# Transposing x1n by VectorE blocks and SBUF-to-SBUF DMAs in place of TensorE

### What is the reference?

```python
x = x + _layernorm(_L0_attn_ref(_layernorm(x), ...))   # a diagonal state-space mixer
x = x + _layernorm(_L0_ffn_ref(_layernorm(x), ...))

# _L0_ffn_ref
x_prev = concatenate([zeros, x[:, :-1, :]], axis=1)    # the token before
xr = mu_r * x + (1.0 - mu_r) * x_prev
xk = mu_k * x + (1.0 - mu_k) * x_prev
r = sigmoid(einsum('btc,dc->btd', xr, W_r))
k = einsum('btc,dc->btd', xk, W_k)
out = r * einsum('btc,dc->btd', square(relu(k)), W_v)
```

### What was edited?

For tiles 1 to 14, VectorE transposes each half of x1n in place in blocks of 32 x 32, and 16 DMAs issued by SyncE move the blocks to their places in x1T. Tiles 0 and 15 keep the TensorE path. x1T loses its first column; the column of the token before is made by a small VectorE operation (`mix_col0`). Three of the four `gate` calls of a step now stand ahead of the k mix on VectorE, and the last behind it; on ScalarE the last two `u4_block` calls stand ahead of the scaling. x1n is laid out by feature chunk.

```diff
-        x1n = sb("x1n", [P, TB, DM])
-        x1T = sb("x1T", [P, CH, TILE + 1])
+        x1n = sb("x1n", [P, CH, TILE])
+        x1T = sb("x1T", [P, CH, TILE])
...
+        def by_pe(t):
+            return isinstance(t, int) and (t == 0 or t == NT - 1)
...
+            def move_x1T(t):
+                sp.wait_ge(x1n_turned, 2 * t)
+                turned = x1n[:, :, :].rearrange("p c (b k) -> p (c b) k", b=TB)
+                moved = x1T[:, :, :].rearrange("p c (b k) -> p (c b) k", b=TB)
+                for g in range(QUADS):
+                    for q in range(QUADS):
+                        sp.dma_start(moved[q * Q:(q + 1) * Q, :, g * Q:(g + 1) * Q],
+                                     turned[g * Q:(g + 1) * Q, :, q * Q:(q + 1) * Q]).then_inc(s_x1T, 16)
             def step(t, par, j, more):          # SyncE
+                if not by_pe(t):
+                    move_x1T(t)
                 if more:
                     sp.wait_ge(x1_done, 4 * t + 4)
                     load_x(par, (j + 1) * TB)
...
                 r_product(u, 2)                 # TensorE
-                t2(t, 0, more)
-                t2(t, 1, more)
+                if by_pe(t):
+                    t2(t, 0)
+                    t2(t, 1)
                 r_product(u, 3)
-                t2(t, 2, more)
-                t2(t, 3, more)
+                if by_pe(t):
+                    t2(t, 2)
+                    t2(t, 3)
...
             def scale_prev(u, for_r, c):        # ScalarE
                 if not for_r and c == 0:
-                    act.wait_ge(evac_done, 4 * u + 4)
+                    if by_pe(u):
+                        act.wait_ge(evac_done, TB if u == 0 else 2 * TB)
+                    else:
+                        act.wait_ge(s_x1T, MOVED * u)
...
-                x1T_block(t, par, 2)
-                x1T_block(t, par, 3)
+                if by_pe(t):
+                    x1T_block(t, par, 2)
+                    x1T_block(t, par, 3)
+                elif more:
+                    u4_block(u, 2)
+                    u4_block(u, 3)
                 for c in range(CH):
                     scale_prev(t, 0, c)
                 for c in range(CH):
                     mix_round(t, 0, c)
-                if more:
-                    u4_block(u, 2)
-                    u4_block(u, 3)
...
+            def turn_x1n(t, pair):              # VectorE
+                if by_pe(t):
+                    return
+                dve.wait_ge(x1n_done, 4 * t + 2 * pair + 2)
+                half = x1n[:, :, 2 * pair * P:2 * (pair + 1) * P]
+                v.transpose(half, half).then_inc(x1n_turned, 1)
...
                 ln3_stats(t, par, 3)
+                turn_x1n(t, 0)
                 x1n_block(t, par, 2)
                 x1n_block(t, par, 3)
+                turn_x1n(t, 1)
+                mix_col0(t, par, 0)
+                if more:
+                    gate(u, 0)
+                    gate(u, 1)
+                    gate(u, 2)
                 mix(t, 0, 0)
                 for c in range(CH):
                     if c < CH - 1:
                         mix(t, 0, c + 1)
                     mix_rest(t, 0, c)
-                    if more:
-                        gate(u, c)
+                if more:
+                    gate(u, 3)
```

More of the change, by code:

```diff
@@ L13 @@
 TB = TILE // P
+Q = 32
+QUADS = P // Q
+MOVED = 16 * QUADS * QUADS
 EPS = 1e-5
@@ L146, in state_space_mixer_and_channel_mixer @@
         u2_done, x1_done, x1n_done, evac_done = sem("u2_done"), sem("x1_done"), sem("x1n_done"), sem("x1T_done")
-        x1c_done = sem("x1T_col0")
+        x1c_done, col0_mixed = sem("x1T_carried"), sem("mix_col0")
+        x1n_turned, s_x1T = sem("x1n_blocks_transposed"), sem("x1T_moved")
         prev_done, mixf_done, mixhi_done, mix_split = sem("prev_scaled"), sem("mixf_done"), sem("mix_hi_done"), sem("mix_split")
@@ L173, in state_space_mixer_and_channel_mixer, with x1n_tokens @@
         V_ORDER = [2, 3, 0, 1]
+        def by_pe(t):
+            return isinstance(t, int) and (t == 0 or t == NT - 1)
+        def x1n_tokens(tb):
+            return x1n[:, :, tb * P:(tb + 1) * P]
         def gated(u, tb):
@@ L263, in att, with t1 @@
                         t1(t + 1, tb)
-            def t1(t, tb, after_t2=True):
+            def t1(t, tb, after_t1=True):
                 pe.wait_ge(xn_done, 4 * t + tb + 1)
@@ L268, in t1 @@
                     pe.wait_ge(xlo_done, 4 * t + tb - 1)
-                elif after_t2:
-                    pe.wait_ge(evac_done, 4 * (t - 2) + 3 + tb)
+                elif after_t1:
+                    pe.wait_ge(xlo_done, 4 * (t - 1) + 3 + tb)
                 for c in range(CH):
@@ L273, in t1, with t2 @@
                 mm.then_inc(t1_ready, 1)
-            def t2(t, tb, after_t1):
+            def t2(t, tb):
                 pe.wait_ge(x1n_done, 4 * t + tb + 1)
                 if tb >= 2:
-                    pe.wait_ge(evac_done, 4 * t + tb - 1)
-                elif after_t1:
-                    pe.wait_ge(xlo_done, 4 * t + 7 + tb)
+                    pe.wait_ge(evac_done, (0 if t == 0 else TB) + tb - 1)
                 else:
-                    pe.wait_ge(evac_done, 4 * t - 1 + tb)
+                    pe.wait_ge(xlo_done, (7 if t == 0 else 4 * t + 3) + tb)
                 for c in range(CH):
-                    mm = pe.transpose(tr_bank[tb % 2][:, c * P:(c + 1) * P], x1n[:, tb, c * P:(c + 1) * P], ident[:, :])
+                    mm = pe.transpose(tr_bank[tb % 2][:, c * P:(c + 1) * P], x1n[:, c, tb * P:(tb + 1) * P], ident[:, :])
                 mm.then_inc(t2_ready, 1)
@@ L318, in first @@
                 for tb in range(TB):
-                    t1(0, tb, after_t2=False)
+                    t1(0, tb, after_t1=False)
                 pe.wait_ge(s_wsplit, 2)
@@ L329, in first @@
                 att_h(0, 2)
-                t1(1, 0, after_t2=False)
-                t1(1, 1, after_t2=False)
+                t1(1, 0, after_t1=False)
+                t1(1, 1, after_t1=False)
                 att_x(0, 3)
@@ L336, in first @@
                 proj(1, (delta_done, 1), (bbar_done, 1))
-                t2(0, 0, after_t1=True)
-                t2(0, 1, after_t1=True)
+                t2(0, 0)
+                t2(0, 1)
                 pe.wait_ge(summed, 4)
                 att_x(1, 0)
-                t2(0, 2, after_t1=True)
-                t2(0, 3, after_t1=True)
+                t2(0, 2)
+                t2(0, 3)
                 att_x(1, 1)
@@ L444, in x1T_block @@
                     act.wait_ge(mixf_done, 8 * t)
[L445 to L449, removed]
+                    act.wait_ge(x1c_done, t)
+                act.wait_ge(t2_ready, (0 if t == 0 else TB) + tb + 1)
+                nc.scalar.copy(x1T[:, :, tb * P:(tb + 1) * P], psum).then_inc(evac_done, 1)
             def scale_prev(u, for_r, c):
                 if not for_r and c == 0:
-                    act.wait_ge(evac_done, 4 * u + 4)
+                    if by_pe(u):
+                        act.wait_ge(evac_done, TB if u == 0 else 2 * TB)
+                    else:
+                        act.wait_ge(s_x1T, MOVED * u)
                     act.wait_ge(mix_split, 8 * u)
@@ L456, in scale_prev @@
                     act.wait_ge(mix_split, 8 * u + c + 1)
-                nc.scalar.mul(mixf[:, c, :], x1T[:, c, 0:TILE],
+                nc.scalar.mul(mixf[:, c, 1:], x1T[:, c, 0:TILE - 1],
                               (nmu_r if for_r else nmu_k)[:, c:c + 1]).then_inc(prev_done, 1)
@@ L556, in step @@
                 sigmoid(u, 2)
-                x1T_block(t, par, 0)
-                x1T_block(t, par, 1)
+                if by_pe(t):
+                    x1T_block(t, par, 0)
+                    x1T_block(t, par, 1)
                 sigmoid(u, 3)
-                x1T_block(t, par, 2)
-                x1T_block(t, par, 3)
+                if by_pe(t):
[4 more added lines that the diff above has]
+                    u4_block(u, 3)
                 for c in range(CH):
@@ L656, in mix @@
                 dve.wait_ge(prev_done, 8 * u + 4 * for_r + c + 1)
-                v.scalar_tensor_tensor(mixf[:, c, :], x1T[:, c, 1:], mu, mixf[:, c, :], ALU.mult, ALU.add).then_inc(mixf_done, 1)
+                v.scalar_tensor_tensor(mixf[:, c, :], x1T[:, c, :], mu, mixf[:, c, :], ALU.mult, ALU.add).then_inc(mixf_done, 1)
             def mix_rest(u, for_r, c, hi=mix_hi, lo=mix_lo):
@@ L674, in ln3_stats, with mix_col0 @@
                 norm_stats(2, tb, x1[:, par, tb, :], bn3, mv3, 4 * t + tb)
+            def turn_x1n(t, pair):
+                if by_pe(t):
+                    return
+                dve.wait_ge(x1n_done, 4 * t + 2 * pair + 2)
+                half = x1n[:, :, 2 * pair * P:2 * (pair + 1) * P]
+                v.transpose(half, half).then_inc(x1n_turned, 1)
+            def mix_col0(u, par, for_r):
+                n = 2 * u + for_r
+                if for_r:
+                    dve.wait_ge(mix_split, 8 * u + 4)
```

(18 more changed lines are left out.)

### What did one profiled run look like?

The page is one execution under the profiler, slowest core; times in us unless marked ns, Lnnn a source line. Parts: engine busy times, 40 slices in busy tenths (PEclk is TensorE's granted clock), DMA queues, the critical chain, the costliest instruction groups (busy, mean ns, idle before and its releaser), DMA issues.

```text
span 957.2 us, 12735 instructions
## 1 busy us (share of the span) xinstructions
PE 918.3 (96%) x4160; PEld 744.4 (78%) x4160; DVE 772.8 (81%) x1387; ACT 549.1 (57%) x881; POOL 338.1 (35%) x532
## 2 busy tenths in 40 slices
PE   5669999999999999999999999999999999999995
PEld 4547788888888888888888888888888888888884
DVE  6879797896969879696997969789696978969673
ACT  4446574655656556575655657465565646555533
POOL 2541344423244442334433233442323444232404
PEclk9899999999999999999999999999999999999999
DMA  8010111101111011111101111110111101001002
GB/s 318 1 44 1 45 45 40 43 7 44 44 44 44 3 43 42 44 44 44 44 0 44 44 44 44 44 44 0 44 44 44 44 27 46 16 2 44 1 1 88
DMA packets 18455, 39.35 MB, mean 41 GB/s; under 512 B 896, under 2 KB 896, under 8 KB 17920
## 3 DMA queue, kind: packets, MB, share of 16 engines
q1 hardware_dynamic: 18432, 39.07, 10.9%
HBM read 22.29 MB, written 16.78 MB: 41 GB/s over the span
## 4 chain that ended last, share of the span: by engine, by line
PE 89%; DVE 6%; POOL 2%; DVEq 1%; ACT 1%; issue 1%; DMA 0%; SPq 0%; POOLq 0%; ACTq 0%
PE kr L225 12%; PE kr L224 12%; PE kr L226 12%; PE av L224 6%; PE av L225 6%; PE av L226 6%; PE zb L224 5%; PE zb L226 5%; PE zb L225 5%; PE bb L225 5%; PE bb L226 5%; PE bb L224 4%; PE tr L284 3%; PE tr L272 3%; DVEq L595 1%; DVE x1n L681 1%
## 5 line engine op out<-in xcount | busy, mean ns | idle before, releaser
L842 POOL TENSOR_TENSOR smalls<-smalls 128x2 f32<-128x2 f32 (+2 forms) x116 | 39.5, 341 | 524.1 <-DVE smalls L596 524.1
L594 DVE BATCH_NORM_STATS2 smalls<-x 128x6 f32<-128x512 f32 x192 | 130.9, 682 | 25.3 <-POOL x L866 20.2
L657 DVE SCALAR_TENSOR_TENSOR mixf<-x1T,vecs,mixf 128x512 f32<-128x512 f32 x128 | 91.6, 746 | 48.6 <-ACT mixf L457 48.6
L464 ACT CAST mix_hi<-mixf 128x512 fp32r<-128x512 f32 x124 | 71.8, 616 | 69.4 <-DVE mixf L657 69.3
L224 PE MATMUL kr<-mix_hi,wk_hi 128*128 128x512 f32 x256 | 101.7, 397 | 3.6 <-issue 3.6
L225 PE MATMUL kr<-mix_lo,wk_hi 128*128 128x512 f32 x256 | 102.7, 401 | 0.0
L226 PE MATMUL kr<-mix_hi,wk_lo 128*128 128x512 f32 x256 | 101.1, 395 | 0.0
L224 PE MATMUL kr<-wr_hi,mix_hi 128*128 128x512 f32 x240 | 98.2, 409 | 0.0
L226 PE MATMUL kr<-wr_hi,mix_lo 128*128 128x512 f32 x240 | 95.5, 398 | 0.0
L225 PE MATMUL kr<-wr_lo,mix_hi 128*128 128x512 f32 x240 | 95.4, 397 | 0.0
L662 DVE TENSOR_TENSOR mix_lo<-mixf,mix_hi 128x512 fp32r<-128x512 f32 x124 | 83.8, 679 | 14.1 <-ACT mix_hi L464 14.0
(11 more groups left out here) (176 smaller groups left out, 2373.0 us busy)
## 6 DMA issues: line engine op xcount, KB each, us to landing
x<-in_x_dram SPq DMA_DIRECT2D x15, 1024.0 KB, 5.0
out_dram<-x SPq DMA_DIRECT2D x15, 1024.0 KB, 4.3
x<-in_x_dram SPq DMA_DIRECT2D x4, 256.0 KB, 3.4
x<-in_w_d_dram SPq DMA_DIRECT2D x1, 1024.0 KB, 6.5
x<-in_w_k_dram SPq DMA_DIRECT2D x1, 1024.0 KB, 11.3
sig<-in_w_r_dram SPq DMA_DIRECT2D x1, 1024.0 KB, 13.2
mixf<-in_w_v_dram SPq DMA_DIRECT2D x1, 1024.0 KB, 15.2
out_dram<-x SPq DMA_DIRECT2D x4, 256.0 KB, 2.0
```

The source lines that it names most:

```text
L464: nc.scalar.copy(mix_hi[:, c, :], mixf[:, c, :]).then_inc(mixhi_done, 1)
L594: v.bn_stats(stats[:, kind, tb % 2, :], in_ap).then_inc(bn, 1)
L657: v.scalar_tensor_tensor(mixf[:, c, :], x1T[:, c, 1:], mu, mixf[:, c, :], ALU.mult, ALU.add).then_inc(mixf_done, 1)
```

### How fast was the old version?

| | before |
|---|---|
| median of 3 runs | 960.09 us (959.77 to 960.78) |
| profiled execution's own time (span) | 957.2 us |
| TensorE matmul busy | 918.3 us (96%) |
| VectorE busy | 772.8 us (81%) |
| ScalarE busy | 549.1 us (57%) |
| GpSimd busy | 338.1 us (35%) |
| DMA packets, all under 8 KB | 18455, 39.35 MB |
| packets under 512 B | 896 |
| mean granted TensorE clock | 0.989 of full |
| chain that ended last | PE 89%, DVE 6%, POOL 2% |

### Faster or slower?

| | before | after |
|---|---|---|
| median | 959.93 us (959.66 to 960.78, 4 runs) | 1060.02 us (1058.34 to 1060.65, 4 runs) |
| profiled span | 957.2 us | 1057.9 us |

What follows compares the result with a forecast made beforehand. TensorE, busy 96% of the span, was taken as the bound; a loop of 1.4 + 13 + 5.8 + 39.5 + about 1.5 us replaces it: 61.2 us, 3.6 more a tile, 50 over 14 tiles, 1010 us, range 942 to 1110 us.

Steps and rivals of the forecast that it cites:

- Removed: 22 us of TensorE time: On TensorE, 16 transposes a tile go: 1.6 us a tile, 22 us over 14 tiles; if nothing else bound, 938 us.
- Slower, because the moves come into the loop: Between x1n and the k product, transpose, transfers and mix form a loop longer than TensorE's 56 us; chance of slower 0.77.
- The moves, put at 13 us: Estimate for a tile's 16 transfers in the gap before the k product, giving a period of 61.2 us.
- 46 us, for packets at today's price each: On the DMA rings, a tile's 1 MB in 128 B packets, each costing 0.091 us like today's mostly 2 KB ones.
- It replaces the 56 us that TensorE needs as soon as the moves pass about 8 us: The loop from x1n through transfers, mix and k product sets the period instead of TensorE once transfers exceed about 8 us.
- the prediction's strongest way to the other side: Small packets cost near their byte share: transfers 8.2 us, loop 56.4 us, 1.2 us saved a tile, about 943 us; faster 0.20.
- The sum, 3.6 us a tile forecast: Period of the loop 61.2 us against 57.6 us for a steady tile: 3.6 us more, 50 us over 14 tiles.
- The 57.6 us: Length of a steady tile in the kernel before, taken as its period with TensorE busy 96% of the span.
- 5.8: The k mix from landing to k product: four scalings (2.57 us), four roundings and a last subtraction, 5.8 us together.
- 1.5 us were put: On VectorE, gate 3 and the next softplus now come behind the mix, adding about 1.5 us to the loop.
- 1.4 us were put: The added VectorE transpose of 128x1024 behind x1n, estimated at 1.4 us, twice a 512-column operation.
- The next x load behind the moves: The next x load queues behind the small packets and may hold VectorE's first statistics of the next tile; no size given.

### Why was the prediction right in direction and short by half?

**What set the time.** The main cause is the wait for the 16 DMAs of a tile. They are issued one behind another by one engine in 10.8 us, the scaling starts 1.5 us behind the last, and they stand on a loop through VectorE and ScalarE that has no slack: x1n, the scaling, the mix, VectorE's softplus clamp that opens the next step, the next x1n. With 1 DMA of 16 issued the kernel took 981.7 us, with all 16 it took 1060.0 us: 78 of the 100 us. The scaling came 5.7 us earlier with one DMA (6.6 us behind x1n in place of 12.3), and the mean period was 5.7 us shorter, 58.0 in place of 63.6 us.

The other 22 us are what the new order, the VectorE transposes and the first move cost together, after TensorE's saving. By the stretches of a period they are mainly VectorE's: from the clamp to x1n it took 42.4 to 42.6 us, with two transposes of 1.2 us, where the kernel before took 40.5 to 41.0, and from x1n to the next clamp 15.3 to 15.8 us where it took 15.7 to 16.1. No run leaves out the transposes alone, so this split is read and not tested.

The parts do not add: the new order alone, with TensorE's transposes, took 1022.4 us (62 more than before), the moves alone in the old order 1127.7 us (167 more), both together 1060.0 us (100 more). The three gates that were put ahead of the mix fill the wait for the DMAs. Without that wait, and with the transposes still on TensorE, they are the wait: VectorE then waited 3.6 us in each of 14 tiles for a v product that TensorE runs behind the transposes of x1n. With one DMA and no transposes on TensorE it was all but gone (0.4 us in the whole run).

**"Removed: 22 us of TensorE time": right in the count, and worth nothing.** The trace of the change has 224 matmuls fewer. TensorE's busy time did not fall with them (918.3 us before, 925.5 us in the change, where part of it ran at the lower clock; 905.5 us with one DMA, at a mean clock of 0.988), and TensorE waits for the k mix 14 times, 88.9 us before matmuls in all.

**"Slower, because the moves come into the loop": right.** 1060.0 us lies on the forecast side of 960 us and in the range of 942 to 1110 us, which is wide. All measured kernels that move a tile are slower than before. The loop itself was drawn through TensorE's k product; the measured one goes through VectorE, as running the k product at full clock changed nothing (1060.5 us).

**The moves, put at 13 us: near the measured size, by luck.** Measured are 12.3 us from the first issue to the scaling. The 13 us were picked between 8.2 us, for issue and landing, and 46 us, for packets at today's price each, and neither end had the right terms. The prediction took an issue for 0.39 us, as the store's, and left open whether packets would cost more. An issue of these moves takes 0.63 us and one starts every 0.67 us. With half the runs in each DMA the 16 issues still took 10.5 us and the kernel 1053.1 us, so it is the count of DMAs that is paid for. With the issue shared by two engines the kernel took 1026.2 us, 34 us less, as the scaling came 2.7 us sooner in a steady tile.

**"It replaces the 56 us that TensorE needs as soon as the moves pass about 8 us": this step failed.** It took the 18 us between x1n and the k product for the room. The room was on another path: on VectorE's, the scaling began 2.4 us after x1n, and in the kernel before VectorE waited for a product of TensorE once, 0.9 us, in the whole run, and for TensorE to take up the last transposes of x1n at most 0.5 us a tile. Its loop filled the period as TensorE's work did. With only the order changed, the scaling came 8.7 us later, the clamp followed it 4.5 us sooner, and the difference was paid in full: the mean period grew by 4.3 us. So the change was slower even with a single move that landed 2.3 us after its issue, 981.7 us, where the prediction's strongest way to the other side (moves of 8.2 us, 943 us) should have held with ease. In that run the scaling still came 6.6 us after x1n, because two u4 blocks stand ahead of it and wait for gate 1 and GpSimd's scales.

**The sum, 3.6 us a tile forecast, 7.0 measured.** The 57.6 us that the forecast took for one tile of the kernel before is no period: k products start there every 56.6 us (467.64, then 524.27). The 1.0 us too much stands in the base and in the loop, so it drops out of the 3.6 us. What is left are four terms, read on the tile above, whose loop took 63.9 us (the mean is 63.6). The moves were 0.7 us shorter than forecast. From the first scaling to the k product it took 7.2 us (506.98 to 514.20), not 5.8, as VectorE and ScalarE alternate there and each waits for the other. The clamp started 2.0 us ahead of the k product in the kernel before (465.61 and 467.64) and 1.8 us behind it in the change (514.20 and 516.03), with gate 3 behind the mix: 3.9 us where 1.5 us were put. From the clamp to x1n, turned, it took 42.5 us in place of 40.5, 2.0 us more where 1.4 us were put; it holds two VectorE transposes of 1.2 us each, where one was counted. Together -0.7 + 1.4 + 2.4 + 0.6 = 3.7 us over the forecast on this tile, 3.4 in the mean.

**The next x load behind the moves.** The prediction named it as a possible wait for VectorE. The waits of the change show VectorE waiting for an x load twice, 3.1 us in all (once, 2.5 us, in the kernel before): no part of the result.

**The halved clock.** Behind TensorE's wait the granted clock drops to 1.2 GHz (0.50 of full from 514.5 to 518.0 us), and a k product starts with matmuls every 0.43 us in place of 0.23. With TensorE kept busy in the wait the clock stayed at 2.4 GHz and the kernel took 1060.5 us, the same as without, so this is not a cause.

### What carries over to other kernels?

An engine at 96% can share its period with a second loop that has no slack. Before work is taken off it and put elsewhere, look at what the engines that feed it wait for over a steady tile, directly and through others. Where they hardly wait for the busy engine, as VectorE here (one wait of 0.9 us for a product of TensorE in the whole run, and at most 0.5 us a tile for its transposes), their own loop fills the period too, and time put on it is paid for: 5.7 us between x1n and the scaling were 5.7 us of period. The elapsed times of one period prove nothing by their sum, which is the period in any kernel. A reordering that hides a wait can have a price of its own, and the price hangs on what else stands in the order: 62 us here with the transposes on TensorE, and hardly any, by the stretches of the kernel with one DMA, without them. Many small DMAs on one issuer cost their number of issues before they cost their bytes.

### What did the runs show of the hardware?

- An issue of a 64 KB SBUF-to-SBUF move in 512 runs of 128 B held SyncE for 0.63 us, and 0.61 us with 256 runs, against 0.39 us for a 1 MB store. The total ring time of the page grew by 0.196 x 16 x 1057.9 - 0.109 x 16 x 957.2 = 1648 us for 118272 packets more, 14 ns for a packet of 128 B, where one of 2 KB took about 90 ns.
- A VectorE transpose of 128x1024 float32 in blocks of 32 took 1.21 to 1.25 us.
- The same x1n operation on 128x512 took a median of 0.55 us in the kernel before, where 12 of 64 took 1.4 us or more, and 33 of 64 did in the change, most of them 1.5 us; each of the slow ones ran beside a GpSimd operation on tiles of x or, once, of a weight. These two lines of the change's timelines start together (the DVE line covers two operations):

```profile
486.55 2.98 DVE L724 TENSOR_SCALAR x1n<-x,smalls 128x512 f32<-128x512 f32 x2 [1.10 <-POOL smalls L897]
...
486.52 2.73 POOL L919 TENSOR_TENSOR x<-x 128x512 f32<-128x512 f32 x2
```

  In the kernel before, the thirteen that overlapped such an addition but started 0.14 us or more ahead of it took 0.54 to 0.55 us. The Trainium skill, "SBUF — State Buffer", SBUF: two separate sides, says that VectorE in a two-port mode and GpSimd share one port pair as an exclusive lock. The lines agree with that, but no run here took the GpSimd addition away, so it stays a reading. It explains little of the result: VectorE's x1n operations took 20 us more in all, but its waits for GpSimd were 30 us less (26.1 in place of 55.7).
